# Probabilities of five more graphs turned by VectorE and exchanged through DRAM

## The edit

Five graphs join the list `EXCHANGED`: graph 1 of pair 5 and both graphs of pairs 6 and 7, in block three. For them `transpose_probs` (15 calls on TensorE) and `probs_out` (15 on ScalarE) go, and `turn_probs` (5 on VectorE), `part_probs` and `join_probs` (5 each on the DMA queue) come. The functions themselves are unchanged; `score_max`, `exponentials`, `largest`, `scale_probs` and `heads_product` take the other layout for these graphs through `head_of` and `like_head`. The order of the calls is new on all engines, in the first half too. The diff, cut to the list and to the places of the added and removed calls:

```diff
@@ -316,7 +316,7 @@
 CONTEXT_BANKS = (((3, 6), (7, 3), (3, 3)), ((6, 4), (7, 6), (0, 1)))
 
 
-EXCHANGED = [(2, 0), (2, 1), (3, 0), (3, 1)]
+EXCHANGED = [(2, 0), (2, 1), (3, 0), (3, 1), (5, 1), (6, 0), (6, 1), (7, 0), (7, 1)]
 KEYS_ON_SCALAR = []
 
 
...
+    join_probs(5, 1)
+    load_rows3(1)
+    part_probs(6, 0)
     load_matrix(16)
-    load_matrix(15)
+    join_probs(6, 0)
+    part_probs(6, 1)
+    join_probs(6, 1)
     load_matrix(17)
-    load_rows3(0)
-    load_rows3(1)
+    part_probs(7, 0)
+    join_probs(7, 0)
+    part_probs(7, 1)
+    join_probs(7, 1)
     load_matrix(18)
     load_adjT(2)
     load_adjT(3)
@@ -855,17 +865,17 @@
...
     transpose_h(4, 0, 1)
     head_scores(6, 0)
     project_v(6, 1)
-    transpose_probs(5, 1, 0)
-    transpose_probs(5, 1, 1)
+    project_out(5, 0)
     transpose_x(7, 0)
     transpose_x(7, 1)
-    transpose_probs(5, 1, 2)
-    project_out(5, 0)
-    heads_product(5, 1)
     left_right(4, 0, 0)
     head_scores(6, 1)
     project_k(7, 0)
     project_k(7, 1)
+    project_q(7, 0)
     project_k(7, 2)
-    project_q(7, 0)
+    heads_product(5, 1)
...
-    project_out(5, 1)
+    left_right(4, 0, 1)
     head_scores(7, 0)
-    left_right(4, 0, 1)
     left_right(4, 0, 2)
-    transpose_probs(6, 0, 0)
-    transpose_probs(6, 0, 1)
-    transpose_probs(6, 0, 2)
     linear3(4, 0, 0)
+    linear3(4, 0, 1)
     scores3(4, 0, 0)
     scores3(4, 0, 1)
-    linear3(4, 0, 1)
+    transpose_h(5, 0, 0)
+    transpose_h(5, 0, 1)
     heads_product(6, 0)
...
     h_high3(4, 0, 0)
     h_high3(4, 0, 1)
-    probs_out(5, 1, 0)
-    probs_out(5, 1, 1)
-    probs_out(5, 1, 2)
     exponentials(6, 0, 0)
-    out_high(5, 1)
+    exponentials(6, 0, 1)
     x_high(7, 0)
     x_high(7, 1)
-    exponentials(6, 0, 1)
     exponentials(6, 0, 2)
     m_high(4, 0, 0)
+    out_high(5, 1)
     exponentials(6, 1, 0)
-    exponentials(6, 1, 1)
     q_out(7, 0)
     q_out(7, 1)
+    exponentials(6, 1, 1)
+    exponentials(6, 1, 2)
     q_out(7, 2)
-    exponentials(6, 1, 2)
     split_high(15)
-    normalise(18)
     m_high(4, 0, 1)
     m_high(4, 0, 2)
-    normalise(19)
-    split_high(16)
-    probs_out(6, 0, 0)
-    probs_out(6, 0, 1)
...
-    h_low3(4, 0, 0)
-    h_low3(4, 0, 1)
+    turn_probs(5, 1)
     score_max(6, 0, 0)
     score_max(6, 0, 1)
     score_max(6, 0, 2)
+    v_out(6, 0)
+    h_low3(4, 0, 0)
+    h_low3(4, 0, 1)
     score_max(6, 0, 3)
-    split_low(14)
-    v_out(6, 0)
+    add_residual(18)
+    x_low(7, 0)
+    x_low(7, 1)
     largest(6, 0)
-    add_residual(18)
+    heads_inverse(6, 0)
+    score_max(6, 1, 0)
+    score_max(6, 1, 1)
+    score_max(6, 1, 2)
+    score_max(6, 1, 3)
+    m_low(4, 0, 0)
+    y_stats(18)
+    turn_probs(6, 0)
     out_low(5, 1)
     v_out(6, 1)
-    x_low(7, 0)
-    x_low(7, 1)
-    y_stats(18)
-    score_max(6, 1, 0)
-    m_low(4, 0, 0)
-    heads_inverse(6, 0)
...
-    score_max(6, 1, 3)
     k_out(7, 1)
     k_out(7, 2)
+    add_residual(19)
     largest(6, 1)
-    add_residual(19)
+    y_aggregate(18)
+    heads_inverse(6, 1)
     y_stats(19)
     y_aggregate(19)
-    heads_inverse(6, 1)
     split_low(15)
     score_max(7, 0, 0)
+    m_low(4, 0, 1)
     score_max(7, 0, 1)
     score_max(7, 0, 2)
...
```

More of the change, by code:

```diff
@@ L527, in load_and_store @@
     load_first(1)
+    load_first(3)
     load_first(2)
-    load_first(3)
+    load_first(4)
     load_first(5)
-    load_first(4)
     load_matrix(2)
+    load_adj(0, 0, 2)
     load_x(2, 2, 4)
-    load_adj(0, 0, 2)
+    load_v_bias(0)
+    load_adjT(0)
+    load_adj(1, 2, 8)
+    load_rows1(0)
     load_x(3, 4, 8)
-    load_adj(1, 2, 8)
-    load_v_bias(0)
     load_matrix(3)
-    load_rows1(0)
+    load_matrix(4)
     load_rows1(1)
-    load_adjT(0)
-    load_matrix(4)
     load_matrix(5)
@@ L545, in load_and_store @@
     load_matrix(6)
+    part_probs(2, 0)
     load_v_bias(1)
-    part_probs(2, 0)
+    join_probs(2, 0)
+    part_probs(2, 1)
     load_adjT(1)
-    join_probs(2, 0)
     load_o_bias()
-    part_probs(2, 1)
+    join_probs(2, 1)
     load_matrix(8)
-    join_probs(2, 1)
+    load_matrix(9)
     part_probs(3, 0)
@@ L1129, in tensor_program @@
     scores3(5, 0, 0)
-    transpose_probs(7, 0, 1)
-    transpose_probs(7, 0, 2)
+    transpose_h(4, 1, 0)
     project_out(6, 1)
+    transpose_h(4, 1, 1)
     scores3(5, 0, 1)
+    transpose_h(6, 0, 0)
     heads_product(7, 0)
[L1135 to L1139, removed]
-    project_out(7, 0)
[L1141 to L1145, removed]
+    left_right(4, 1, 0)
+    transpose_delta3(5, 0, 0)
+    transpose_delta3(5, 0, 1)
+    project_out(7, 0)
+    context3(5, 0, 0)
+    context3(5, 0, 1)
+    transpose_h(6, 0, 1)
     left_right(4, 1, 1)
     left_right(4, 1, 2)
-    transpose_h(6, 0, 1)
+    linear3(6, 0, 0)
+    heads_product(7, 1)
+    left_right(6, 0, 0)
+    scores3(4, 1, 0)
     project_out(7, 1)
[L1150 to L1153, removed]
     scores3(4, 1, 1)
     left_right(6, 0, 1)
-    linear3(6, 0, 0)
     left_right(6, 0, 2)
+    transpose_h(5, 1, 0)
     linear3(4, 1, 0)
     linear3(4, 1, 1)
-    transpose_h(5, 1, 0)
+    scores3(6, 0, 0)
     transpose_h(5, 1, 1)
-    scores3(6, 0, 0)
     scores3(6, 0, 1)
@@ L1465, in scalar_program @@
     probs_out(1, 1, 2)
+    q_out(3, 0)
+    q_out(3, 1)
+    heads_copy(1, 1)
+    exponentials(2, 1, 0)
     normalise(2)
-    q_out(3, 0)
-    heads_copy(1, 1)
-    q_out(3, 1)
+    exponentials(2, 1, 1)
+    exponentials(2, 1, 2)
+    h_out(1, 0, 0)
     exponential(0, 0, 1)
     normalise(3)
[L1472 to L1475, removed]
     h_out(1, 0, 1)
     heads_copy(2, 0)
-    exponential(1, 0, 0)
     split_high(6)
     split_high(7)
+    exponential(1, 0, 0)
+    relu(0, 0)
     q_out(3, 2)
-    relu(0, 0)
     h_out(0, 1, 0)
@@ L2139, in vector_program @@
     score_max(1, 0, 0)
+    maxima(0, 0, 0)
+    exp_bias(0, 0, 0)
     score_max(1, 0, 1)
@@ L2142, in vector_program @@
     score_max(1, 0, 3)
+    split_low(4)
     add_residual(1)
-    maxima(0, 0, 0)
     y_stats(1)
-    y_aggregate(1)
     score_max(1, 1, 0)
+    score_max(1, 1, 1)
+    k_out(2, 0)
+    k_out(2, 1)
+    deltas(0, 0, 0)
     heads_inverse(1, 0)
-    exp_bias(0, 0, 0)
-    score_max(1, 1, 1)
     score_max(1, 1, 2)
     score_max(1, 1, 3)
-    split_low(3)
-    split_low(4)
-    deltas(0, 0, 0)
-    k_out(2, 0)
-    k_out(2, 1)
+    y_aggregate(1)
     k_out(2, 2)
@@ L2176, in vector_program @@
     score_max(2, 1, 2)
+    score_max(2, 1, 3)
+    heads_inverse(1, 1)
+    turn_probs(2, 0)
+    y_aggregate(2)
+    v_out(2, 1)
     k_out(3, 0)
     k_out(3, 1)
-    score_max(2, 1, 3)
-    turn_probs(2, 0)
-    v_out(2, 1)
     heads(1, 1)
-    heads_inverse(2, 0)
     k_out(3, 2)
@@ L2223, in vector_program @@
     score_max(3, 0, 2)
-    masked_delta(1, 0, 0)
-    centre(0, 0, 1)
+    deltas(1, 0, 0)
     score_max(3, 0, 3)
     split_low(7)
+    heads_inverse(2, 1)
     y_stats(4)
+    masked_delta(1, 0, 0)
+    y_aggregate(4)
+    denominator(1, 0, 0)
+    v_out(3, 1)
+    turn_probs(3, 0)
     linear_out(1, 0, 1, 0)
-    v_out(3, 1)
-    y_aggregate(4)
-    heads_inverse(3, 0)
+    linear_out(0, 1, 0, 0)
     join(1, 0, 0)
-    turn_probs(3, 0)
-    z_stats(1, 0, 0)
+    heads(2, 1)
     linear_out(1, 0, 1, 1)
+    add_residual(5)
+    split_low(8)
     deltas(1, 0, 1)
-    linear_out(0, 1, 0, 0)
-    linear_out(0, 1, 0, 1)
-    split_low(8)
-    denominator(1, 0, 1)
     maxima(2, 0, 0)
     exp_bias(2, 0, 0)
+    linear_out(0, 1, 0, 1)
+    y_stats(5)
     linear_out(1, 0, 1, 2)
-    z_variance(1, 0, 0)
-    heads(2, 1)
-    add_residual(5)
-    maxima(0, 1, 0)
-    masked_delta(1, 0, 1)
-    y_stats(5)
-    deltas(2, 0, 0)
-    y_aggregate(5)
-    exp_bias(0, 1, 0)
-    linear_out(0, 1, 0, 2)
-    join(1, 0, 1)
-    deltas(0, 1, 0)
-    denominator(2, 0, 0)
-    z_stats(1, 0, 1)
-    masked_delta(0, 1, 0)
-    linear_out(2, 0, 0, 0)
-    linear_out(2, 0, 0, 1)
-    z_variance(1, 0, 1)
+    maxima(0, 1, 0)
+    exp_bias(0, 1, 0)
+    masked_delta(1, 0, 1)
+    y_aggregate(5)
+    z_stats(1, 0, 0)
+    deltas(0, 1, 0)
+    linear_out(0, 1, 0, 2)
+    denominator(1, 0, 1)
+    z_variance(1, 0, 0)
+    join(1, 0, 1)
+    z_stats(1, 0, 1)
+    centre(1, 0, 0)
+    deltas(2, 0, 0)
+    denominator(0, 1, 0)
+    z_variance(1, 0, 1)
+    linear_out(2, 0, 0, 0)
+    heads_inverse(3, 0)
+    linear_out(2, 0, 0, 1)
+    masked_delta(0, 1, 0)
+    denominator(2, 0, 0)
     heads(3, 0)
+    add_residual(6)
     maxima(0, 1, 1)
-    masked_delta(2, 0, 0)
-    centre(1, 0, 0)
-    add_residual(6)
     y_stats(6)
     y_aggregate(6)
-    denominator(0, 1, 0)
+    masked_delta(2, 0, 0)
     exp_bias(0, 1, 1)
     join(0, 1, 0)
+    linear_out(0, 1, 1, 0)
+    linear_out(0, 1, 1, 1)
     linear_out(2, 0, 0, 2)
-    linear_out(0, 1, 1, 0)
     maxima(2, 0, 1)
-    linear_out(0, 1, 1, 1)
     deltas(0, 1, 1)
     exp_bias(2, 0, 1)
-    z_stats(0, 1, 0)
-    join(2, 0, 0)
-    deltas(2, 0, 1)
     score_max(3, 1, 0)
@@ L2285, in vector_program @@
```

(352 more changed lines are left out.)

582 lines of the change are left out of this document (267 added, 315 removed).

## The program it belongs to

```python
# third block
q = (x @ Wq.T).reshape(b, n, 12, 32)
k = (x @ Wk.T).reshape(b, n, 12, 32)
v = (x @ Wv.T + bv).reshape(b, n, 12, 32)
scores = einsum('bqhd,bkhd->bhqk', q, k) * 384 ** -0.5 + bias    # bias = adj + adj
scores = where(any(scores != 0, axis=-1, keepdims=True), scores, -inf)
p = nan_to_num(softmax(scores, axis=-1))
out = einsum('bhqk,bkhd->bqhd', p, v).reshape(b, n, h)
x = layernorm(x + out @ Wo.T + bo)
# fourth block, twice: ctx = normalised(exp(u) * adj) @ h_lin, u from h @ W_left.T and h @ W_right.T
```

## Where the time went without the edit

| what | value |
|---|---|
| time, median of 3 runs | 403.13 us (402.86 to 403.78) |
| profiled execution, its own time | 404.32 us |
| span of its slowest core, the one shown | 402.6 us (cores 399.8 to 402.6) |
| TensorE busy | 382.0 us, 95% |
| VectorE busy | 300.3 us, 75% |
| ScalarE busy | 226.8 us, 56% |
| GpSimd busy | 205.3 us, 51% |
| DMA moved | 26.04 MB, mean 65 GB/s |

### One profiled run, no edit

One profiled execution on the slowest core, in us unless ns is written; L12 is line 12 of the kernel. 1 busy time (PEld: TensorE's weight loads), 2 busy tenths in 40 slices (PEclk: granted clock), 3 DMA queues, 4 the chain that ended last, 5 costly groups with the idle time before them and its releaser, 6 DMA issues. The chain is left out here.

```text
span 402.6 us, 9282 instructions; the slowest of 8 cores (399.8 to 402.6 us)
## 1 busy us (share of the span) xinstructions
PE 382.0 (95%) x3129; PEld 351.3 (87%) x3129; DVE 300.3 (75%) x1076; ACT 226.8 (56%) x711; POOL 205.3 (51%) x303
## 2 busy tenths in 40 slices
PE   8989999999999999999989999999999999999980
PEld 7979999898989898899888989998989999999850
DVE  3473879689868878889998889857675645478686
ACT  4397987657227214423657977767964244443452
POOL 2303132266325767484677491634584543564885
PEclk9989999999999999999999999999999999999996
DMA  6975025624500450203002003080010000000012
GB/s 182 220 209 123 2 60 140 191 93 126 158 0 3 125 150 0 61 0 119 1 2 60 3 2 120 0 173 7 2 59 2 15 0 2 14 3 2 20 61 79
DMA packets 19254, 26.04 MB, mean 65 GB/s; under 512 B 1284, under 2 KB 18694, under 8 KB 19206
## 3 DMA queue, kind: packets, MB, share of 16 engines
q1 hardware_dynamic: 19200, 25.43, 23.4%
q10 hardware_dynamic: 6, 0.00, 0.0%
HBM read 20.71 MB, written 4.72 MB: 63 GB/s over the span
## 5 line engine op out<-in xcount | busy, mean ns | idle before, releaser
L1282 ACT ACTIVATE probs<-scores,neg_max 128x128 f32<-128x128 f32 x192 | 74.3, 393 | 10.5 <-DVE neg_max L1813 10.5
L102 PE MATMUL psum<-high,hT_low 128*128 128x384 f32 x192 | 68.8, 358 | 0.7 <-issue 0.6
L103 PE MATMUL psum<-low,hT_high 128*128 128x384 f32 x192 | 64.7, 337 | 0.0
L104 PE MATMUL psum<-high,hT_high 128*128 128x384 f32 x192 | 64.6, 337 | 0.0
L1813 DVE CUSTOM_DVE_ANT_0 scores<-psum,edge_bias 128x128 f32<-128x128 f32 x192 | 42.5, 286 | 6.7 <-POOL edge_bias L2780 2.7
L102 PE MATMUL psum<-xT_high,low 128*128 128x256 f32 x144 | 42.9, 298 | 1.1 <-DVE low L1754 0.6
L102 PE MATMUL psum<-hT_high,low 128*128 128x256 f32 x144 | 41.4, 288 | 0.8 <-ACT delta_T L1380 0.8
L104 PE MATMUL psum<-xT_high,high 128*128 128x256 f32 x144 | 40.8, 283 | 0.0
L103 PE MATMUL psum<-xT_low,high 128*128 128x256 f32 x144 | 40.8, 283 | 0.0
L104 PE MATMUL psum<-hT_high,high 128*128 128x256 f32 x144 | 40.6, 282 | 0.0
L103 PE MATMUL psum<-hT_low,high 128*128 128x256 f32 x144 | 40.5, 281 | 0.0
(11 more groups left out here) (157 smaller groups left out, 1104.7 us busy)
## 6 DMA issues: line engine op xcount, KB each, us to landing
exchanged_probs<-scores SPq DMA_DIRECT2D x4, 768.0 KB, 3.3
probs<-exchanged_probs SPq DMA_DIRECT2D x16, 192.0 KB, 4.3
out_dram<-x SPq DMA_DIRECT2D x8, 192.0 KB, 1.9
raw<-in_L_gnn_WlT_dram SPq DMA_DIRECT2D x2, 576.0 KB, 10.7
raw<-in_L_gnn_WsT_dram SPq DMA_DIRECT2D x2, 576.0 KB, 7.9
raw<-in_L_gnn_WrT_dram SPq DMA_DIRECT2D x2, 576.0 KB, 4.4
raw<-in_L_gnn_W_leftT_dram SPq DMA_DIRECT2D x2, 576.0 KB, 4.2
raw<-in_L_gnn_W_rightT_dram SPq DMA_DIRECT2D x2, 576.0 KB, 4.4
```

The source lines that it names most:

```text
L102: pe.matmul(out, sl, mh, start=(i == 0), stop=False)
L103: pe.matmul(out, sh, ml, start=False, stop=False)
L104: last = pe.matmul(out, sh, mh, start=False, stop=(i == n - 1))
L1282: ins = act.activation(head_of(core.probs, k, g, pos), head_of(core.scores, k, g, pos), ACT.Exp, scale=-1.0, bias=core.neg_max[:, g, pos:p ...
```

## Forecast, written ahead of the run

The prediction took TensorE to bound the kernel where the change acts. It summed 403.1 - 7.8 (removed turning matmuls) + 2.5 (late probabilities and VectorE's queue) = 397.8 us, range 394.5 to 402.0.

## On the chip

The kernel now needs 1.0% more time.

The kernel after took 407.62 us (407.33 to 407.71), the kernel before 403.32 us on the same chip; the ratio is 1.0103, 95% interval 1.0088 to 1.0117. Faster by 5.5 us (403.3 to 397.8) was forecast, slower by 4.3 us, 1.0%, came. The median over all cores was 400.2 us in the executions of the kernel before that were timed beside the experiments and 403.5 us in those of the kernel after; the median of the slowest cores was 401.9 and 405.9 us.

What follows compares the result with a forecast made beforehand.

Steps and rivals of the forecast that it cites:

- The reordered first half has little idle time to win: New call order in the first half: little to gain there, and no term of its own in the sum.
- 60 matmuls are worth 7.8 us: TensorE, third block: 15 turning steps of four matmuls removed, at 0.130 us each, save 7.8 us.
- What it no longer does there comes off the time: TensorE, busy 19.31 to 20.00 of 20 us at 220-260 and 280-300 us: removed work shortens the time unless a new wait replaces it.
- 2.5 us for late probabilities and VectorE's queue: Charge of 2.5 us for probabilities arriving late and VectorE's queue holding up what TensorE waits for.
- the first reason: Late probabilities: 9.4 us from their end through turn, store and load to the head product; part of the 2.5 us charge.
- The way named for a slower outcome: VectorE's five turns, waiting for GpSimd's scalings, hold TensorE up 2 us each: 10 us of waits, 405 us; slower had chance 0.11.

Runs made afterwards that it cites:

- the 6.8 us stall at a score bank: Kernel after with every engine's calls up to about 240 us in the order of the kernel before, all five graphs exchanged; 427.51 us, no ratio.

## Review

### Why the prediction was wrong

**The main cause.** The change was slower by 4.3 us because its new order of the calls, ahead of the graphs that it newly exchanges, makes TensorE late by about 5 us at 240 us (median of the cores 237.55 to 242.77 us at the same call). With the new order up to 240 us and nothing more exchanged behind it the kernel took 410.13 us against 403.7 us (ratio 1.0159); with all five graphs exchanged and the old order kept up to 217 us it took 404.88 us against 403.67 us beside it (1.0033); compare 407.62 us for the change as it was (1.0103). By the median of the cores TensorE came 2.9 us late to the head scores of pair 4, at 184 us, some 55 us before the first new turn; in the kernel with nothing more exchanged it was 2.6 us late there and 5.0 us at 240 us.

**"The reordered first half has little idle time to win": the step that failed.** It was read as a bound on the gain and never as a risk, so the new order stood in the sum with nothing. From 40 to 200 us TensorE (core 2) was busy 39.4 to 39.9 us of each 40, so an order could win some 1.5 us there and lose any amount. The order lost 2.9 us by 184 us. 2.2 us of that lie between the head scores of pairs 3 and 4, 97.1 us where it was 94.9 us, with the same calls done: 1.2 us in one wait on a PSUM bank that VectorE empties with `linear_out` (1.4 us, where the old order waited 0.2 us); the rest is in no single wait, as the same matmuls count about 1.1 us more busy time. What was lost ahead of pair 3 differs from core to core. By 240 us it lost another 1.4 us, and up to 2.9 us more on cores whose clock fell. There TensorE waits 1.7 us for score maxima that stand late in VectorE's queue, a wait that the old order did not have. With the old order put back up to 200 us only, the stretch of 184 to 240 us lost 3.5 us by itself, part of it perhaps where the two orders meet, and the kernel took 406.76 us.

**"60 matmuls are worth 7.8 us": too large.** Busy time counts the overlap of pipelined matmuls. In the timeline of before, core 2, twelve of them start at 211.74 us and the next work starts at 213.04 us, 0.108 us each, so the 60 hold TensorE for an estimated 6.5 us. This term was off by 1.3 us.

```profile
211.74 1.47 PE L665 MATMUL psum<-ident,probs 128*128 128x128 f32 x12
213.04 0.81 PE L760 MATMUL psum<-linear,delta_T 128*128 128x384 f32 x2
```

**"What it no longer does there comes off the time": mostly not.** From the scores of pair 6 to the last product TensorE took 151.0 us on four of the cores before, and 151.0 us on all cores with the new order in front but nothing more exchanged; it took 149.5 us with the five graphs exchanged. So of 6.5 us freed some 1.5 us came off. TensorE at nine tenths does not mean that removed work comes off. As we read the trace, the turning matmuls had stood where results of the fourth block were not ready yet; with them gone TensorE waits 1.3 us for `h` from ScalarE, 1.0 us for a score bank and 0.9 us for VectorE's `delta`; none of these waits is there with the old turning. They are 3.2 of the 5.0 us that did not arrive; the rest is spread over small stops that were not told apart.

**"2.5 us for late probabilities and VectorE's queue": half of what was missing, and the first reason wrong.** The head products waited 0.1 us in total, so the DMA's way cost nothing. Waits of other kinds took the 3.2 us named above, and 5.0 us of the 6.5 us did not arrive. Even so this half of the sum came out on the forecast's side, 1.5 us faster; it is the order in front that turned the sign.

**The way named for a slower outcome (each turn holds TensorE up by 2 us) was not it.** With the turns cut to one block column, 7.9 us less of VectorE's time, the kernel took 406.68 us (1.0079), 1.0 us less. A turn costs by where it stands: with one of the five put behind the four score-maximum calls that follow it, TensorE waited 2.7 us ahead of that graph's head product and the kernel was slower still (ratio 1.0243).

**The last microsecond.** The median core lost 3.3 us and the slowest core 4.0 us. TensorE's granted clock fell to its lower level (0.5) for a few microseconds on some cores right after the waits at 187 and 224 us; core 3 of the profiled execution has both, and is the slowest:

```profile
core 3: us, PE busy (x) PEld busy (x) DVE busy (x) ACT busy (x) POOL busy (x), PEclk, DMA share, GB/s
187.00:192.00 5.00, 4.96 (x38) 4.87 (x39) 4.78 (x34) 1.22 (x4) 2.64 (x4) 0.66 0.01 3
225.00:229.00 4.00, 3.53 (x16) 3.56 (x16) 3.54 (x17) 3.81 (x11) 2.04 (x7) 0.58 0.26 94
```

The mean clock is 0.66 and 0.58 in these stretches. From the scores of pair 4 to those of pair 6 TensorE took 54.7 us on the five cores without a drop, 56.0 us on the two with the later one and 57.6 us on core 3 with both. In the kernel before no core's clock fell between 28 and 390 us.

**What stays open.** No run had the exchanging part behind an order that is level at 240 us and free of a stall or a displaced turn, so whether these five exchanges can make the kernel faster is not shown, though the part behind 240 us is 1.5 us shorter with them; the nearest, with the old order to 217 us, has cores at 399.9 to 402.2 us against 399.8 to 402.6 us of before, and a ratio of 1.0033. Which engine's list carries the loss up to 184 us was not tried apart; from 215 to 240 us it is not TensorE's own, which is the same in both kernels.

### What to carry to other kernels

When a change removes work and also reorders what stands around it, follow one call through both traces at several places before blaming the removed or added work: here the loss was complete before the added work began. Follow it on all cores: one pair of cores showed 4.0 us where the medians showed 2.9 us. On an engine that is already at 99%, a new order is a risk with little gain to set against it, and it deserves its own term in the sum. Price removed matmuls by start-to-start time in the timeline, not by busy time, and ask what was not yet ready while they ran.

### What the runs showed of the hardware that was not expected

Waits of TensorE of no more than 1.4 us each, at 187 and 224 us, were followed on some cores by a drop of the granted clock to its lower level (0.5), on others not, though the waits are the same on all: both drops on core 3, the later one on cores 2 and 6, none on the other five. A drop cost 1.3 to 1.6 us of the way from the scores of pair 4 to those of pair 6 (54.7 us without, 56.0 us with one, 57.6 us with both). After the 6.8 us stall at a score bank the clock fell on all eight cores. Cores 0, 1, 4 and 5 came back to 1.00; cores 2, 3, 6 and 7 stayed at 0.81 to the end of the dense work, here core 2:

```profile
core 2: us, PE busy (x) PEld busy (x) DVE busy (x) ACT busy (x) POOL busy (x), PEclk, DMA share, GB/s
242.00:250.00 8.00, 3.22 (x11) 3.16 (x12) 5.68 (x28) 3.19 (x16) 1.50 (x2) 0.57 0.33 102
260.00:400.00 140.00, 138.98 (x985) 130.67 (x985) 92.76 (x275) 67.31 (x190) 70.11 (x93) 0.81 0.23 64
```

The Trainium skill, TensorE: Matmul & The Clock Gate, Part 1: The HAM clock gate, tells of a throttle that takes the whole die to 13/16 of the clock, 0.8125. The level agrees with the 0.81 here; that it takes a whole die does not, since cores 0 and 1 of the same die ran at 1.00 in that stretch, and the measurement decides.
